# Keys and first values of the second cross attention moved between the experts' combinations and norm

### Which function is being tuned?

```python
x = x + _L0_ffn_ref(_layernorm(x), controller, f1, f2, bias)   # experts; ends in the combination
x = x + _L1_xattn_ref(_layernorm(x), ctx_1024, Wq, Wk, Wv, Wp, bp)

def _L0_ffn_ref(...):
    ...
    inter = jnp.einsum('...besf,esfd->...besd', inner, f2)
    out = jnp.einsum('...besd,...btes->...btd', inter, perm)   # the combination

def _L1_xattn_ref(x, y, Wq, Wk, Wv, Wp, bp):
    q = (x @ Wq.T).reshape(B, N, H, D)      # needs the normed x
    k = (y @ Wk.T).reshape(B, L, H, D)      # needs the context alone
    v = (y @ Wv.T).reshape(B, L, H, D)      # needs the context alone
    attn = jax.nn.softmax(SCALE * jnp.einsum('bnhd,blhd->bhnl', q, k), axis=-1)
    out = jnp.einsum('bhnl,blhd->bnhd', attn, v).reshape(B, N, C)
    return out @ Wp.T + bp
```

### What does the change do?

FIRST4, the list of steps ahead of the first attention, now begins inside the expert stage: combinations ("c"), norm and transposes ("t"), keys ("k") and the first value job alternate, and the queries ("q") come after. The fillers of this norm are gone. These first jobs fill banks of SC instead of SB, since SB's banks hold the combinations, transposes and queries (`ring4`). Chunk 0 is loaded earlier, its high part is made by ScalarE before the transposes of the experts' output are read out, and its low part by GpSimd instead of VectorE; the query weight is loaded after those transposes instead of before them, and chunk 1 after the last combination. The addition of the bias row bp to x moves into the list at the fourth chunk. The large buffer R is laid out anew so that chunk 0 and the keys don't overlap what the experts still read. Before the first scores, TensorE waits for all of these first jobs to be read out.

```diff
@@ -163,9 +163,13 @@
 
 LATE4 = [("w", t) for t in piece_tiles(KC - 1)]
 EARLY4 = projections()[:-len(LATE4)]
-FIRST4 = [("h", 0), ("q", 0)] + EARLY4 + [("g", 0)]
+BEGIN4 = EARLY4[:EARLY4.index(("v", 0))]
+REST4 = EARLY4[EARLY4.index(("v", 1)):]
+K0 = [x for x in BEGIN4 if x[0] == "k"]
+FIRST4 = [("c", 0), K0[0], ("c", 1), ("t", 0), K0[1], ("c", 2), ("t", 1), K0[2], ("c", 3), ("t", 2), K0[3], ("t", 3),
+          ("v", 0), ("q", 0), ("h", 1)] + REST4 + [("g", 0)]
 BATCH4 = [attention(LATE4 + EARLY4, begins=b == 0, ahead=b < B - 2) for b in range(B - 1)]
-CONTROL4 = "sohgq-mbpzelRNrEUA0C"
+CONTROL4 = "sohgq-mbpzelRNrEUA0Cct"
 
 
 
...
@@ -352,6 +356,10 @@
         SB = psum("SB", [P, 2048])
         BK = [SB[:, k * 512:(k + 1) * 512] for k in range(4)]
 
+        def ring4(steps, n):
+
+            return SC[:, n * 512:(n + 1) * 512] if steps is FIRST4 else BK[n]
+
         def view(a, n, *dims):
 
             v = R[:, a:a + n]
...
@@ -632,13 +641,16 @@
             sp.wait_ge(*filled("inner", 3))
             inc(sp.dma_start(wraw[0], natural(Wk4)), "wk4_in", 16)
             inc(sp.dma_start(wraw[1], natural(Wv4)), "wv4_in", 16)
-            sp.wait_ge(*filled("inter", 15))
-            inc(sp.dma_start(wq4, natural(Wq4)), "wq4_in", 16)
-            inc(sp.dma_start(bprow, bp4.unsqueeze(0).to_broadcast([P, D])), "bp_in", 16)
 
             def load_chunk(b, c):
                 n, at = NC * piece_n(c, 1), NC * piece_keys(c).start
                 inc(sp.dma_start(low[c % 2][:, 0:n], ctxt[b, :, at:at + n]), f"chunk_in{c % 2}", 16)
+
+            load_chunk(0, 0)
+            sp.wait_ge(*filled("inter", 15))
+            inc(sp.dma_start(bprow, bp4.unsqueeze(0).to_broadcast([P, D])), "bp_in", 16)
+            sp.wait_ge(*filled("intert", 15))
+            inc(sp.dma_start(wq4, natural(Wq4)), "wq4_in", 16)
 
             def projected(b, c):
 
...
@@ -651,7 +663,7 @@
                 sp.wait_ge(sem(f"full4_{n}"), before + k + 1)
 
             def load_batch(b):
-                for c in range(KC):
+                for c in range(b == 0, KC):
 
                     if c >= 2:
                         projected(b, c - 2)
...
@@ -659,7 +671,7 @@
                         projected(b - 1, c + 2)
                     load_chunk(b, c)
 
-            sp.wait_ge(*filled("intert", 15))
+            sp.wait_ge(*filled("y3", NT - 1))
             for b in range(B):
                 load_batch(b)
 
...
@@ -723,6 +735,9 @@
             for w in range(2):
                 pool.wait_ge(sem("whigh"), w + 1)
                 inc(pool.tensor_tensor(wlow[w], wraw[w], whigh[w].bitcast(F32), ALU.subtract), "wlow")
+                if w == 0:
+                    pool.wait_ge(sem("high"), 1)
+                    inc(pool.tensor_tensor(low_r[0], low[0], high_r[0].bitcast(F32), ALU.subtract), "split_first")
             pool.wait_ge(sem("wq4_in"), 16)
             split_weight(pool, wq4, wq4_high, wq4_low, "wq4_split")
 
...
@@ -933,9 +948,11 @@
                 else:
                     inc(copy(pt1[0:MR, MF, :], bk[0:MR, 0:P]), f"read1_{g}")
 
-        def steps4(eng, run):
+        def steps4(eng, run, then=None):
 
             run(FIRST4, None, None)
+            if then:
+                then()
             for b in range(B - 1):
                 run(BATCH4[b], b, b % 2)
             run(LAST4, B - 1, 1)
...
@@ -1105,22 +1122,18 @@
                                      start=True, stop=True)
                 last.then_inc(filled("y3", tt)[0], 1)
 
-            normed(pe, 3, combination, (1.8, 1.2, 0.5, 1.8))
-            running(pe, 1.0)
-
-            all_read(pe, "ln3", 4)
-            pe.wait_ge(sem("wq4_split"), 2)
-            for ec in range(NC):
-                columns = slice(ec * P, (ec + 1) * P)
-                product_in_parts(pe, "q4", ec, (wq4_high[:, :, columns], wq4_low[:, :, columns]),
-                                 (norm_high, norm3_low))
-            for i in range(4):
-                pe.wait_ge(*readout("q4", i))
+            def queries4():
+
+                all_read(pe, "ln3", 4)
+                pe.wait_ge(sem("wq4_split"), 2)
+                for ec in range(NC):
+                    columns = slice(ec * P, (ec + 1) * P)
+                    product_in_parts(pe, "q4", ec, (wq4_high[:, :, columns], wq4_low[:, :, columns]),
+                                     (norm_high, norm3_low))
 
             for n in range(SKIP4):
                 inc(pe.nop(), f"full4_{n}")
             inc(pe.nop(), "z4")
-            pe.wait_ge(sem("wlow"), 2)
 
             def three_products(out_, w, wcols, c, ccols, keys_first, within):
 
...
@@ -1142,7 +1155,7 @@
 
                     n, k = at[x]
                     pe.wait_ge(sem(f"read4_{n}"), before + k + 1)
-                    return BK[n]
+                    return ring4(steps, n)
 
                 def done4(x, ins):
                     inc(ins, f"full4_{at[x][0]}")
...
@@ -1159,10 +1172,13 @@
                     (kind, x), first = job, begun.get(job, 0)
                     c, ecs = x if kind == "k" else (piece_of(x), (0,))
                     if first == 0:
-                        if kind == "k" and ecs[0] == 0:
-                            pe.wait_ge(sem("split"), KC * nxt + c + 1)
+                        if steps is FIRST4 and c == 0 and (ecs[0] == 0 or kind == "v"):
+                            pe.wait_ge(sem("wlow"), 1 if kind == "k" else 2)
+                            pe.wait_ge(sem("split_first"), 1)
+                        elif kind == "k" and ecs[0] == 0:
+                            pe.wait_ge(sem("split"), KC * nxt + c)
                         bank4(job)
-                    begun[job], bk = n, BK[at[job][0]]
+                    begun[job], bk = n, ring4(steps, at[job][0])
                     for i, ec in enumerate(ecs):
                         within = range(max(first - 12 * i, 0), min(n - 12 * i, 12))
                         if within and kind == "k":
...
@@ -1176,7 +1192,13 @@
 
                 for kind, x in steps:
                     job = kind, x
-                    if kind == "p":
+                    if kind == "c":
+                        combination(x)
+                    elif kind == "t":
+                        norm_transposes(pe, 3, x)
+                    elif kind == "q":
+                        queries4()
+                    elif kind == "p":
                         some(*x)
                     elif kind == "k":
                         done4(job, some(job, 12 * len(x[1])))
...
@@ -1186,7 +1208,7 @@
                         if x == 0:
                             pe.wait_ge(sem("qb"), b + 1)
                             for n in range(RING4):
-                                pe.wait_ge(sem(f"read4_{n}"), keys_read(steps, b, n))
+                                pe.wait_ge(sem(f"read4_{n}"), N_FIRST4 + 1 if b == 0 else keys_read(steps, b, n))
                         pe.wait_ge(sem("sub4"), 24 * b + 3 * x + 3)
                         for r in range(2):
                             rows = slice(64 * u + 32 * r, 64 * u + 32 * r + 32)
...
@@ -1334,7 +1356,8 @@
                                              stop=k == NC - 1)
                         done4(job, last)
 
-            steps4(pe, run4)
+            steps4(pe, run4, lambda: all_read(pe, "q4", NC))
+
         @block.vector
         def _(dve):
             norm(dve, 0, lambda tt: dve.wait_ge(sem(f"x{tt}_in"), 16), late=1)
...
@@ -1469,16 +1492,6 @@
 
             evacuate(dve, "d", "inter", inter_dst)
             evacuate(dve, "d", "intert", lambda gp: (intern[:, gp, :], bank("intert", gp)[:, :]))
-            for tt in range(NT + 1):
-                if tt < NT:
-                    norm(dve, 3, add_row("y3"), tiles=range(tt, tt + 1))
-                if tt:
-                    norm_low(dve, 3, tt - 1, norm3_low)
-
-
-            dve.wait_ge(sem("bp_in"), 16)
-            for tt in range(NT):
-                inc(dve.tensor_tensor(X[:, tt, :], X[:, tt, :], bprow, ALU.add), "xbp")
             for n in range(RING4):
                 inc(dve.nop(), f"read4_{n}", 1 + (n < SKIP4))
             inc(dve.nop(), "o4_read")
...
@@ -1491,7 +1504,7 @@
                 def copied(x, dst, src):
                     n, k = at[x]
                     dve.wait_ge(sem(f"full4_{n}"), before + k + 1)
-                    inc(dve.tensor_copy(dst, src(BK[n])), f"read4_{n}")
+                    inc(dve.tensor_copy(dst, src(ring4(steps, n))), f"read4_{n}")
 
                 def split_low(c, of=nxt):
 
...
@@ -1501,7 +1514,11 @@
                                           high_r[c % 2][:, 0:n].bitcast(F32), ALU.subtract), "split")
 
                 for kind, x in steps:
-                    if kind == "v":
+                    if kind == "c":
+                        norm(dve, 3, add_row("y3"), tiles=range(x, x + 1))
+                    elif kind == "t":
+                        norm_low(dve, 3, x, norm3_low)
+                    elif kind == "v":
                         n = tile_keys(x)
```

(57 more changed lines are left out.)

### Where does the old version spend its time?

One profiled execution on the slowest core, in us unless ns is written; L12 is line 12 of the kernel. 1 busy time (PEld: TensorE's weight loads), 2 busy tenths in 40 slices (PEclk: granted clock), 3 DMA queues, 4 the chain that ended last, 5 costly groups with the idle time before them and its releaser, 6 DMA issues.

```text
span 1188.1 us, 35228 instructions
## 1 busy us (share of the span) xinstructions
PE 1145.1 (96%) x16186; PEld 866.1 (73%) x16186; DVE 622.2 (52%) x979; ACT 433.4 (36%) x824; POOL 332.1 (28%) x362
## 2 busy tenths in 40 slices
PE   8988999989899999999999999999999999999896
PEld 5533454589688788788888888888888878855673
DVE  2011259555412645645645655655655565576667
ACT  1010152214333434433533533433533543435342
POOL 0000000015000242433334333424433343364512
PEclk9899999999999999999999999999999999999999
DMA  9999980344001101101100200200111110320000
GB/s 369 370 416 410 396 314 30 122 163 160 30 18 59 37 20 60 38 20 61 38 20 24 73 20 24 73 19 24 44 37 37 38 38 20 131 82 2 21 1 36
DMA packets 27620, 115.75 MB, mean 97 GB/s; under 512 B 2504, under 2 KB 3016, under 8 KB 22352
## 3 DMA queue, kind: packets, MB, share of 16 engines
q1 hardware_dynamic: 27472, 113.50, 25.8%
HBM read 112.44 MB, written 1.05 MB: 96 GB/s over the span
## 4 chain that ended last, share of the span: by engine, by line
PE 87%; DVE 6%; DMA 3%; issue 2%; ACT 1%; POOL 0%; SPq 0%; DVEq 0%; ACTq 0%; POOLq 0%
PE SB L431 50%; PE SB L422 7%; PE SC L1202 6%; PE SB L1232 4%; DMA R<-in_ctx_t 3%; PE SB L1268 2%; PE SC L1011 2%; PE SC L1211 2%; PE SC L987 1%; PE SB L987 1%; PE SB L1088 1%; PE SB L1075 1%; PE SC L1194 1%; PE SB L1251 1%; PE SB L415 1%
## 5 line engine op out<-in xcount | busy, mean ns | idle before, releaser
L1716 ACT COPY R<-SB 64x512 f32<-64x512 f32 (+1 forms) x224 | 116.7, 521 | 193.4 <-PE SB L431 191.8
L431 PE MATMUL SB<-high,whigh 128*128 128x512 f32 (+2 forms) x512 | 180.7, 353 | 1.0 <-ACT Z L444 1.0
L1519 DVE TENSOR_REDUCE LN<-SC 128x64 f32<-128x768 f32 x128 | 116.6, 953 | 121.8 <-PE SC L1202 121.8
L431 PE MATMUL SB<-high,wlow 128*128 128x512 f32 (+2 forms) x512 | 178.7, 349 | 0.0
L431 PE MATMUL SB<-low,whigh 128*128 128x512 f32 (+2 forms) x512 | 177.4, 346 | 0.0
L431 PE MATMUL SB<-wlow,high 128*128 128x512 f32 (+1 forms) x416 | 165.8, 399 | 0.0
L431 PE MATMUL SB<-whigh,high 128*128 128x512 f32 (+1 forms) x416 | 164.5, 395 | 0.0
L431 PE MATMUL SB<-whigh,low 128*128 128x512 f32 (+1 forms) x416 | 164.1, 394 | 0.0
L736 POOL TENSOR_TENSOR added<-LN 128x768 f32<-128x768 f32 x32 | 58.8, 1838 | 253.3 <-ACT LN L1748 253.3
L736 POOL TENSOR_TENSOR added<-Z 128x768 f32<-128x768 f32 x32 | 58.6, 1832 | 248.8 <-ACT Z L1748 248.8
L431 PEld LDWEIGHTS SB<-high,whigh 128*128 128x128 f32 x512 | 96.7, 189 | 13.2 <-issue 1.4
(11 more groups left out here) (234 smaller groups left out, 1869.3 us busy)
## 6 DMA issues: line engine op xcount, KB each, us to landing
R<-in_ctx_t SPq DMA_DIRECT2D x32, 1024.0 KB, 6.1
R<-in_ctx SPq DMA_DIRECT2D x8, 3072.0 KB
R<-in_ctx_t SPq DMA_DIRECT2D x16, 644.0 KB, 7.1
R<-in_f SPq DMA_DIRECT2D x4, 2048.0 KB, 15.2
R<-in_f SPq DMA_DIRECT2D x1, 8192.0 KB, 25.4
R<-in_ctx_t SPq DMA_DIRECT2D x12, 512.0 KB, 3.6
R<-in_Wk SPq DMA_DIRECT2D x3, 1024.0 KB, 9.6
R<-in_Wv SPq DMA_DIRECT2D x3, 1024.0 KB, 7.7
```

Source lines behind the costliest of these rows:

```text
L431: last = pe.matmul(out_, lhs[a][:, k, :], rhs[b][:, k, :], start=n == 0, stop=n == 3 * NC - 1)
L1519: inc(dve.tensor_reduce(tops[:, r * T:(r + 1) * T], sc_head[:, :, r, 0:6 * T].rearrange("p g (a q) -> p q g a", q=T), AX.XY, ALU.max), "ha ...
L1716: last = act.copy(keys[nu][64 * half:64 * half + 64, pairs, first * P:first * P + full], src[:, :, 0:full])
```

### How long did it take before?

| | |
|---|---|
| time, median of 3 | 1188.18 us |
| span of the profiled execution | 1188.1 us |
| TensorE matmul busy | 1145.1 us (96%) |
| VectorE, ScalarE, GpSimd busy | 52%, 36%, 28% |
| chain that ended last | PE 87%, DVE 6%, DMA 3%, issue 2% |
| from 292.5 to 308.2: TensorE, VectorE, ScalarE busy | 12.83, 12.53, 4.49 us of 15.70 |
| filler matmuls (L864) from 284 to 330 | 58, 7.9 us |
| mean granted TensorE clock | 0.992 |

### Did it help?

Run time stayed within half a per cent, down by 0.22%.

The kernel takes 1187.13 us (median of 20 runs, 1181.92 to 1190.66) where the kernel before, run beside it, takes 1190.10 (20 runs, 1187.75 to 1191.74). The ratio is 0.9978, 95% interval 0.9970 to 0.9986: faster by 3.0 us, not by the 10 that were forecast, and outside the range given. The profiled execution spans 1185.4 us, against 1188.1.

The account below looks back on a forecast made before the run. TensorE was taken to bound the kernel, busy 96% of the span, except in the norm after the experts. Filling that norm saves 9.9 us, overlapping tails perhaps 0.6 more, hand-overs take some back: 1178.0 us, range 1176.5 to 1181.5.

Parts of the forecast that it names:

- the four key jobs and the first value job: Norm after the experts: 60 matmuls, 13.60 us, replace fillers; next value job starts at 324.1 instead of 334.0, 9.9 us less.
- The rival that was named: Norm after the experts: key copies delay square roots, exposing 11.4 us in all; end about 1190; no separate chance given.
- Step 1: Norm after the experts: each tile's chain takes 2.84 us, covered by a 2.72 us key job and mostly transposes; stall near zero.
- Step 2: Chunk 0 before the first key job: its low part is ready at 291.5, ahead of 293.5; no cost given for its load.
- Step 3: After the queries and first value jobs: everything later is the same TensorE work, moved forward, with no loss given.

### Why was the prediction wrong?

**The main cause.** TensorE's idle time around the norm was filled as forecast, which was worth 10.4 us. But the kernel became only 3.0 us faster (1187.13 against 1190.10 us), because three costs that the forecast had put at nothing took 9.7 us back in the profiled execution: 2.8 us where GpSimd held up a step of VectorE, 3.1 us around breaks in TensorE's stream beside one more large load, and 3.8 us in the last stretch, behind a break that had not been there.

**What held.** The forecast said that the four key jobs and the first value job would fill TensorE's idle time around the norm. They do: from the first combination to the first job behind them the kernel gained 7.6 us (from 41.5 us to 33.9). Together with the 2.8 us of one wait that is 10.4, where 9.9 to 10.5 had been worked out. The rival that was named, ScalarE's key copies holding back the square roots, did not come: the square root of tile 1 ran at 301.41, at once behind VectorE's variance.

**Step 1 that failed: "A tile's chain from adding the row to the normed rows is 2.84 us", and with it "the stall is near zero".** The shortfall in the stage itself comes from this: the chain was taken from a trace in which GpSimd was all but through. Before, its low part of the query weight ran from 291.51 to 296.06, and the first normalising step started at 295.81 and still took 0.55 us. The new layout lets the query weight be loaded only when the experts' output has been transposed, so GpSimd's instruction came at 301.72, 0.12 us ahead of VectorE's step for tile 1, which then took 4.70 us instead of 0.55. TensorE waited 2.77 us. With GpSimd's instruction cut into four, the step took 1.42 us, the wait was gone, and the kernel ran at 1183.97 us, ratio 0.9939 to before (0.9920 to 0.9958). In the same series of runs a variant that kept the long instruction, and only loaded chunk 0 later, took 1186.39 us (0.9963). The wait can cost more than its own length: in two of the three traces with the long instruction and nothing put into the wait, the whole stage took 35.3 and 35.5 us instead of 31.1 without the wait, since the granted clock stood at 0.50 for 2 us behind it. The trace of before had a warning: of its eight normalising steps that write R, the longest took 3389 ns where the median was 547. It began at 1065.74, while two memsets ran on GpSimd, and ended 0.3 us after them.

The Trainium skill, SBUF — State Buffer, section "Who interferes with whom", says that VectorE and GpSimd share a pair of ports as an exclusive lock: whoever starts first keeps it for the whole instruction, and `tensor_scalar` is one of the operations that can need it. This case's trace agrees: 4.70 us behind a 4.54 us instruction, 1.42 behind a quarter of it, while the additions from PSUM (L1408) that ran beside other GpSimd instructions kept their 0.69.

**Step 2 that failed: the load of chunk 0 was counted as free.** The forecast followed when the chunk is ready for the keys, and had no term for what its 1 MB does to others meanwhile. Issued behind two weight loads of 1 MB each, it kept the DMA engines busy until about 277 us, and TensorE's stream of matmuls broke off for 0.49 and 1.98 us in the experts' second products, which had run without a gap. The kernel before with one such load added, which nobody uses, has a gap of 1.65 us there and is 1.9 us slower (1192.27 against 1190.41, ratio 1.0016). In the changed kernel, issuing the load 9 us later moved the large gap by 127 matmuls and did not remove it. In the profiled pair this part lost 3.1 us.

**Step 3 that failed: "Everything later is the same work on TensorE, moved forward".** The work is the same, but 54 filler matmuls and their weight loads were gone from TensorE's stream, and the places where it breaks off moved by that much: 75 instead of 23 matmuls into the same series near 1032 us. Another such place lies in the fast score matmuls near 1104 us. It costs 1.48 us by itself, and in the profiled execution the granted clock then fell from 1.00 to 0.50 for 5 us, so the last stretch, from a series of 104 short matmuls near 1096 us (1102 before) to the end, took 89.4 us where it had taken 85.7. Three more traces with the changed order have this gap, without the low clock, and took 87.4 to 87.9 us. With 27 small matmuls put in ahead of the transposes of tile 1, which restore the old places, the gap is gone and the stretch takes 85.7 us. But the gap was missing as well, and the stretch took 85.6 us, in the one trace of a variant with the pieces and the later load, whose order on TensorE is that of the change. So the place of the break follows the stream; whether it costs time there differs from execution to execution. That the restored places are what took the gap away is likely and not shown. The time with the small matmuls, 1183.90 us (ratio 0.9951), doesn't show it either: the changed kernel measured a second time had 0.9955, and the small matmuls also fill the wait of step 1. Nor is it known where the slower executions lose their time: of the 20 runs of the change, eight had a mean granted clock of 0.986 to 0.988 and took 1187.8 to 1190.7 us, the other twelve 1181.9 to 1187.8, and the profiled one, with the low clock near the end, is among the twelve.

**The sum.** Of a profiled gain of 2.7 us: 10.4 from filling the norm, 1.0 from a faster start that the change doesn't touch and 1.0 spread over the batches, less 2.8 for the step held by GpSimd, 3.1 around the gaps under the loads and 3.8 in the last stretch. The first loss was taken away by an edit and a gap like that of the second was made by one; the third is measured, but what brings it is shown only in part. That the breaks in TensorE's stream are instruction blocks arriving late is an inference, from their spacing and from the 127 instruction packets of 2.08 MB in the page of the profile (16.4 KB each, the size of one block of 254 matmuls and weight loads if each takes about 64 bytes). The late gap bears it out: in the four traces that have it, an instruction packet comes 6.5 to 6.8 us behind the start of those 104 short matmuls, and in the trace of the same order without the gap 2.3 us behind it. Why it comes late in some executions, and why the gap begins only about 1.3 us after it, stays open. So does how much of the spread over the batches belongs to the change.

The Trainium skill, Runtime: NRT & Kernel Launch, section "Instruction fetch mechanics", says that instructions come in blocks of 16 KiB, 256 instructions, over a DMA queue of the engine's own, and calls the cost of crossing a boundary mostly hidden. The spacing here agrees (127 matmuls and as many weight loads). Mostly hidden agrees too, as the 512 second products of the kernel before ran without a gap; but where a large gap came among small matmuls, it measured 1.2 to 2.5 us.

### What carries over to other kernels?

When work is moved beside a norm on VectorE, look at what GpSimd does at that moment in the new order, not of the old: a long GpSimd instruction between on-chip buffers can hold a `tensor_scalar` for its whole length, and cutting it into pieces bounds the wait at one piece. Don't count a large load as free because it lands in time: look at what TensorE does meanwhile. It may be better placed where TensorE runs long matmuls, not hundreds of short ones, which no run here tried. And after any edit that removes instructions, look for new gaps far behind it: a break in a dense series of matmuls near the end took 1.5 us here, and 3.8 with the low clock behind it. Take more than one trace before blaming it, since it isn't in every execution.

### What did the runs show that was not expected?

- A single 1 MB load added to two others breaks off TensorE's stream by 1.65 us, though TensorE uses nothing of its data.
- Breaks in TensorE's stream come in steps of about 127 matmuls, and taking 54 matmuls out slid one of them by 52.
- After a wait of 2.8 us the granted clock fell in two of three traces: with the change measured again it was 0.70 from 306 to 310 us, and with the later load 0.50 from 308 to 310. In the first trace it was 1.00 from 307 to 311, and so it was with the wait filled by small matmuls.
- 27 matmuls of 64 columns in two passes took 3.29 us at the full granted clock, 61 ns for each of the 54, twice what the experts' products of the same width took (15.3 us for 512, 30 ns each).
